# Storing a scan input's four parts in one transfer, and reordering two queues around the scan

## The edit

Each slot's bd high and low parts now go into one buffer of four interleaved parts per batch, and one transfer per batch stores them (two per slot in place of four). POOL writes both copies of a part in one instruction with 64 columns in place of 32. After the last turn, the late pair's x, C and decays are queued ahead of the early pair's bd. In the scan, the load of the decays is queued ahead of the first x, and POOL's copy of the decays comes ahead of the first bd spreads; in later chunks it keeps its place.

```diff
-        bd_high, bd_low = ([sb(f"{n}{s}", [S, EB, N_STATE], dt) for s in range(NS)] for n, dt in (("bd_high", f32r), ("bd_low", f32)))
+        bd_parts = [sb(f"bd_parts{s}", [S, EB, 4, N_STATE], f32r) for s in range(NS)]
...
                 def send_bd(i, pair):
                     for s in pair:
                         sp.wait_ge(bd_low_ok[s], i + 1)
-                        for part in range(4):
-                            half = bd_low[s][:, :, :] if part % 2 else bd_high[s][:, :, :].bitcast(f32)
-                            sp.dma_start(scan_rows(K["bd_d"], i, s, part), half).then_inc(bd_sent[s], 16)
+                        for e in range(EB):
+                            rows = K["bd_d"][bass.ds(i * 32, 32), :, :].rearrange("(q b) t c -> t q b c", q=4)[:, :, s * EB + e, :]
+                            sp.dma_start(rows, bd_parts[s][:, e, :, :].bitcast(f32)).then_inc(bd_sent[s], 16)
...
+                send(TURNS - 1, LATE)
                 send_bd(TURNS - 1, EARLY)
-                send(TURNS - 1, LATE)
                 send_bd(TURNS - 1, LATE)
...
+                def twice(v):
+                    return v[:, :, :].unsqueeze(2).to_broadcast([S, EB, 2, N_STATE])
+
                 def split_bd(n, pair):
                     for s in pair:
                         pool.wait_ge(bd_ok[s], n)
-                        pool.wait_ge(bd_sent[s], 64 * n)
+                        pool.wait_ge(bd_sent[s], 32 * n)
                         pool.sem_inc(bd_go[s], 1)
-                        pool.tensor_copy(bd_high[s][:, :, :], bd[s][:, :, :]).then_inc(bd_high_ok[s], 1)
+                        pool.tensor_copy(bd_parts[s][:, :, 0:4:2, :], twice(bd[s])).then_inc(bd_high_ok[s], 1)
                     for s in pair:
                         pool.wait_ge(bd_high_ok[s], n)
-                        pool.tensor_tensor(bd_low[s][:, :, :], bd[s][:, :, :], bd_high[s][:, :, :].bitcast(f32), ALU.subtract).then_inc(bd_low_ok[s], 1)
+                        pool.tensor_tensor(bd_parts[s][:, :, 1:4:2, :].bitcast(f32), twice(bd[s]), bd_parts[s][:, :, 0:4:2, :].bitcast(f32),
+                                           ALU.subtract).then_inc(bd_low_ok[s], 1)
...
                 sp.dma_start(bd_all[:, 0:STEPS, :], K["bd_d"][:, 0:STEPS, :]).then_inc(bd_loaded, 16)
+                sp.dma_start(decay[:, :, :], K["ad_d"].rearrange("(g b) s t -> (b s) g t", g=G)).then_inc(resident_in, 16)
                 load_x(sp, 0, 0)
-                sp.dma_start(decay[:, :, :], K["ad_d"].rearrange("(g b) s t -> (b s) g t", g=G)).then_inc(resident_in, 16)
...
                     ins.then_inc(c_ok[k], 1)
+
+                def keep_decay(c, k):
                     pool.tensor_copy(decay_now[k][:, :, :], decay[:, :, bass.ds(c * STEPS + k * HALF, HALF)]).then_inc(decay_ok[k], 1)
...
                         spread_c(c + 1, k)
+                        keep_decay(c + 1, k)
 
                 pool.wait_ge(bd_loaded, 16)
                 for k in range(2):
+                    keep_decay(0, k)
                     spread_bd(0, k)
                     spread_c(0, k)
```

More of the change, by code:

```diff
@@ L1273, in _ @@
                 for s in range(NS):
-                    for sent, n in ((xn_sent, 4), (bd_sent, 4), (c_sent, 1), (ad_sent, 1)):
+                    for sent, n in ((xn_sent, 4), (bd_sent, 2), (c_sent, 1), (ad_sent, 1)):
                         sp.sem_inc(sent[s], 16 * n)
```

## The computation

```python
xn = (xc - mu) / jnp.sqrt(var + 1e-05) * ln_g + ln_b
Bm, Cm, dt = jnp.split(xn @ W_xproj.T, 3, axis=-1)
dt = jnp.tanh(dt @ W_dt.T + b_dt) * 0.01
A = -jnp.tanh(A_log)
Ad = 1.0 + dt * A
Bd = Bm * jnp.minimum(jnp.linalg.norm(xn, axis=-1, keepdims=True), 1.0)

def step(h, inputs):
    ad, bd, xt, ct = inputs
    h = jnp.clip(h * ad[:, :, None] + bd[:, :, None] * xt[:, None, :], -10.0, 10.0)
    yt = jnp.einsum('bd,bdh->bh', ct, h)
    return (h, yt)
```

## Where the time went without the edit

| what | value |
|---|---|
| profiled execution's own time | 1721.26 us |
| span of its trace | 1719.5 us |
| PE busy | 1346.9 us (78%) |
| DVE busy | 1197.7 us (70%) |
| ACT busy | 758.6 us (44%) |
| POOL busy | 638.3 us (37%) |
| granted TensorE clock, mean | 0.903 |
| DMA, mean over the span | 60 GB/s |

### Its profile

How to read it: one execution, slowest core, us unless ns; L and a number is a source line. 1 busy time by engine, 2 the same in 40 slices (tenths; PEclk the granted TensorE clock), 3 DMA queues, 4 the chain that set the end, 5 groups by cost and what they waited for, 6 DMA issues and landing times. The chain is left out here.

```text
span 1719.5 us, 33075 instructions
## 1 busy us (share of the span) xinstructions
PE 1346.9 (78%) x10056; PEld 968.4 (56%) x10056; DVE 1197.7 (70%) x3112; ACT 758.6 (44%) x2595; POOL 638.3 (37%) x873
## 2 busy tenths in 40 slices
PE   4786877877848889999985566559999997884995
PEld 2665656666635566666664344325555555763774
DVE  3787777878746678888872877558888884443554
ACT  1443443433427668777872333323333322341441
POOL 0442433424411112212111455535454532655663
PEclk8998999999979999999997677669999997897998
DMA  5000000000069991000000133531111203112334
GB/s 181 1 0 1 0 0 0 0 0 0 0 141 204 204 207 18 0 0 0 0 0 16 52 109 114 150 96 68 52 71 49 73 25 102 40 38 68 82 88 156
DMA packets 136426, 103.34 MB, mean 60 GB/s; under 512 B 27142, under 2 KB 127498, under 8 KB 134050
## 3 DMA queue, kind: packets, MB, share of 16 engines
q1 hardware_dynamic: 131810, 93.98, 22.4%
q0 software_dynamic: 4544, 8.47, 1.5%
HBM read 43.63 MB, written 59.70 MB: 60 GB/s over the span
## 5 line engine op out<-in xcount | busy, mean ns | idle before, releaser
L428 POOL TENSOR_TENSOR scored<-lifted,is_type 128x512 f32<-128x512 f32 x64 | 81.3, 1271 | 302.5 <-ACT lifted L362 302.4
L939 ACT ACTIVATE weight<-PS,head_nmax 128x128 f32<-128x128 f32 x512 | 145.2, 385 | 17.1 <-DVE head_nmax L1072 17.1
L1811 PE MATMUL PS<-x3T,diag 128*128 128x256 f32 x512 | 143.3, 403 | 3.7 <-DVE x3T L1932 3.6
L1869 ACT ACTIVATE diag<-ident,decay 128x128 f32<-128x128 f32 x256 | 86.4, 393 | 109.1 <-PE PS L1811 84.8
L1925 DVE SCALAR_TENSOR_TENSOR grown<-x3T,decay_now,PS 128x256 f32<-128x256 f32 x256 | 111.6, 477 | 22.4 <-POOL decay_now L1757 7.4
L369 ACT ACTIVATE prob<-logit,neg_max 128x128 f32<-128x128 f32 x128 | 50.0, 392 | 174.5 <-DVE neg_max L482 174.5
L303 PE MATMUL PS<-ident,ac 128*128 128x128 f32 x512 | 72.6, 293 | 58.5 <-ACT v_tok L354 58.5
L1811 PEld LDWEIGHTS PS<-x3T,diag 128*128 128x128 f32 x512 | 90.2, 196 | 21.1 <-issue 4.1
L1932 DVE TENSOR_SCALAR x3T<-PS 128x512 f32<-128x512 f32 x128 | 88.3, 690 | 17.3 <-PE PS L1811 11.2
L1072 DVE TENSOR_REDUCE head_nmax<-PS 128x4 f32<-128x512 f32 x128 | 85.2, 679 | 21.3 <-PE PS L800 21.3
L303 PEld LDWEIGHTS PS<-ident,ac 128*128 128x128 f32 x512 | 60.5, 148 | 68.7 <-DVE ac L458 63.1
(11 more groups left out here) (343 smaller groups left out, 3725.7 us busy)
## 6 DMA issues: line engine op xcount, KB each, us to landing
rows_d<-no_row SPq DMA_DIRECT2D x7, 3640.0 KB, 43.2
x_part<-xn_d SPq DMA_DIRECT2D x16, 1024.0 KB, 4.7
xn_d<-xn_high SPq DMA_DIRECT2D x32, 256.0 KB, 2.7
xn_d<-xn_low SPq DMA_DIRECT2D x32, 256.0 KB, 3.1
xnT<-rows_d SPq DMA_DIRECT2D x78, 65.0 KB, 1.9
gateT<-y_d SPq DMA_DIRECT2D x16, 256.0 KB, 5.7
rows_d<-no_row SPq DMA_DIRECT2D x1, 3705.0 KB, 42.7
xT<-in_xT SPq DMA_DIRECT2D x1, 2048.0 KB, 9.9
```

The costliest lines, as they stand in the source:

```text
L428: pool.tensor_tensor(scored[s][:, :, 0:2, :], lifted[s][:, :, :, :], is_type[s][:, :, 0:2, :], ALU.mult)\
L939: ins = act.activation(weight[s][:, n, :], PS[:, 4 + 2 * s + r % 2, j * S:(j + 1) * S], ACT.Exp, bias=head_nmax[s][:, n:n + 1])
L1811: mm = pe.matmul(PS[:, bank(j, g), (g % 2) * DI:(g % 2 + 1) * DI], diag[:, j % DIAGS, g, :], state[(j - 1) % RING][:, g, :], start=False, ...
L1869: ins = act.activation(diag[:, j % DIAGS, g, :], ident[:, :], ACT.Copy, scale=decay[:, g, bass.ds(c * STEPS + j, 1)])
```

## Forecast, written ahead of the run

The prediction took the sync queue's in-order issues to bound the scan inputs' end, and the decay copy to delay the scan's start. Terms -5.5 - 2.5 + 0.3 = -7.7 us gave 1713.5 us, range 1707 to 1718.5.

## Timing with the edit

New time over old: 0.9936, so faster.

The changed kernel took 1709.65 us (median of four runs, 1707.01 to 1710.87) against 1722.07 us for the kernel before (1719.18 to 1722.93). The ratio is 0.9936, with a 95% interval of 0.9915 to 0.9956: 11.0 us less, between 7.6 and 14.6 (the two medians by themselves are 12.4 apart). The profiled execution took 1708.65 us, its span is 1706.9 us, its mean granted TensorE clock 0.908.

A forecast was written before the change was run, and what follows sets the result against it.

The forecast's parts named there:

- The tail is as long as the queue takes to issue: End of the scan inputs: the sync queue issues transfers in order, so fewer issues and earlier x end it 6.8 us earlier.
- Of these 6.8 the sum took 5.5: End of the scan inputs: 5.5 us counted, since a transfer with twice the pieces may not be issued as quickly.
- The splits with 64 columns cost under 1 us: Earlier turns of the scan inputs: POOL's wider splits add under 1 us; the sum has +0.3.
- The scan's start gives 2.5 us: Scan's first steps: the decay copy first removes DVE's 7.44 us wait; 2.5 us taken, between nothing and up to 6.
- the better outcome: Scan's start: if POOL's run does not hold DVE's clip again, PE's outputs start up to 6 us earlier.
- The suspicion that POOL's run held the clip: Scan's start: the state's second clip took 4.35 us, until POOL's spreads ended; if held again, the 7.4 us give nothing.

## Review

### Why the prediction was right, and which term it mis-sized

The gain has two causes of nearly the same size. The larger is the order of one small copy: with GpSimd's copy of the decays ahead of the first spreads, and nothing else changed, the kernel took 1712.53 us against 1720.64 (7.9 us less, 5.3 to 10.3), where the whole change brought 11.0. In the trace of the whole change the scan is 7.5 us shorter by it. The other is the shorter tail of the scan inputs, 6.5 us in that trace. The two parts add up to 14 us there; stretches ahead of them were 2 us longer in that profile, 1.2 of it in code that wasn't changed. Run one at a time, the copy order, the single transfers (5.2 us less) and the order of the last turn's stores (2.1 less) add up to 15.2 us against 11.0 for all of them; the intervals overlap, and no run shows that the parts work against each other. The forecast, 7.7 us less (1713.5), had the direction and both places right, and its range held the time; the sum was short, mostly by one term.

- **The tail is as long as the queue takes to issue. Right.** The prediction read the gap between the last compute and the scan's first instruction as the sync queue's issues in order. It reckoned 6.8 us: 4.1 for eight fewer issues, and 2.7 for a start some 4.6 us earlier, less a wait for the low half of x. GpSimd's idle time there fell from 14.25 to 7.70 us, 6.55 less. With one transfer per batch alone it fell by 3.3, with x queued ahead of bd alone by 3.0. Had the transfers set the length, the same bytes and pieces in fewer transfers would have given nothing.
- **Of these 6.8 the sum took 5.5, since a transfer of twice the pieces might be issued more slowly. Too careful by 1 us.** The large one takes 0.53 us of the queue, the small one 0.51; its landing took 1.9 us instead of 1.7. The Trainium skill, in "DMA: Bandwidth & Descriptors", under "Issuing engines are not separate DMA queues", calls the sequencer's time to start a transfer usually small relative to the transfer. Here one issue takes 0.51 us, nearly a third of the 1.7 us from issue to landing; and as the transfers overlap while the issues follow one another, eight small stores take the queue 4 us, longer than any one of them is under way.
- **The splits with 64 columns cost under 1 us, 0.3 in the sum. Right.** With one transfer per batch and the wider splits alone, the stretch from the first input matmul to the last silu grew from 152.5 to 152.6 us. With the whole change it was 153.3; where the rest comes from was not found.
- **The scan's start gives 2.5 us. This is the term that was mis-sized: it measured 7.5.** The prediction gave it two outcomes, nothing if GpSimd's run of spreads held the vector engine's clip of the state (the last instruction of a scan step) again and up to 6 us if not, and took a value between them; for where between them it gave no reason. The clip was held for 0.3 us at most (0.73 us instead of 4.35, and 0.42 when nothing is in its way), since it now came in the last 0.45 us of the first run of spreads; the clips of the next steps, beside the second run, took 0.42 and 0.85 us. So 5.4 us were there by the first output matmul, near the 6 of the better outcome. What the prediction left out is the clock: with the copy last, TensorE stood idle for 3.42 and 2.22 us and stayed at the lower level for 17 us after its first matmul; with the copy first it was at full clock after 5.6. The first two steps of outputs, 3.74 and 2.90 us long with the copy last, took 2.06 and 2.07, and by the last clip this was worth another 2.1 us.
- **The suspicion that POOL's run held the clip was right.** With the copy left last and GpSimd only made to wait, before its second run of spreads, until that clip was done, the clip took 0.42 us and the kernel 1714.73 us, 5.5 less (2.9 to 8.1). So of the scan's 7.5 us, 4.3 can be had without touching the wait of 7.4 us that the copy order removes. The hold lasted a little longer than the prediction read: GpSimd's eight bd spreads ended at 1142.96 and its four C spreads at 1144.02, the clip at 1144.30. The Trainium skill, in "SBUF — State Buffer", under "Who interferes with whom", says that of a vector instruction in one of its two-port modes, which tensor_scalar can enter, and a GpSimd instruction, the one that issues first blocks the other for its whole length. The traces agree that the clip can be blocked beside GpSimd's spreads, but the hold lasted 3.9 us beyond the clip's 0.42, while each spread takes 0.58, so the measurement goes further than one instruction.
- **The load of the decays ahead of the first x, to which the prediction gave no term, gave nothing that the traces show.** With the copy order alone the scan's stretch is as short (281.7 us against 281.4 with the whole change); the block of loads took 9.1 us before, 9.4 after. It was not run by itself.

### What to carry to other kernels

Where a phase ends with many small transfers on one queue, count its issues after the compute ends. Here they took the queue about half a microsecond each, up to 0.75 for the large ones, and another 2.4 to 2.6 us passed before the next phase's first instruction; merging transfers, or starting those that are ready, shortened the tail by about the issue time saved. A small copy that the first consumer of a phase needs belongs ahead of the long producers on its engine. An instruction that usually takes 0.4 us and shows 4 us beside another engine's run may be waiting for that engine, and pausing the engine for a trial tells. Here such a wait at a phase's start was paid twice, in itself and in a TensorE clock that rose later.

### What was not expected of the hardware

The clip meant here is the vector engine's last instruction of each scan step, which clips the state of the second pair of groups. It was held in every kernel of this study in which the first of these clips met GpSimd's second run of eight bd spreads: for 4.35 us in the kernel before, 4.17 with one transfer per batch alone, and 3.66 with only the order of the last turn's stores changed. The rows of the latter two:

```profile
1138.04 4.17 DVE L1943 TENSOR_SCALAR x3T<-grown 128x512 f32<-128x512 f32 x1
```

```profile
1135.51 3.66 DVE L1935 TENSOR_SCALAR x3T<-grown 128x512 f32<-128x512 f32 x1
```

In each, the eight spreads beside it ran at the pace that they have with no clip beside them (4.65 to 4.66 us), and the clip ended only after them: in the last two while GpSimd was at its four smaller C spreads, which then took 1.37 and 1.38 us instead of 1.09, and in the kernel before at the small decay copy behind these, which took 0.41 us instead of 0.21. The same holds, in small, where the copy comes first: there the first clip met the end of the first run and ended 0.3 us after it, in 0.73 us with the whole change and 0.74 with the copy order alone.

All later clips got through. With GpSimd made to wait for the first clip, the second took 0.79 us beside eight spreads that took 4.84; with the whole change, clips of 0.42 and 0.85 us fell into a run of 5.08, and no other clip of the scan took more than 0.90. So in these six traces only the scan's first clip stays shut out over several spreads, until all eight are done, and never a later one; the 0.3 us of the two kernels with the copy first are no more than a single spread of 0.58 us could cause. Why that is so was not settled by these runs. That it was the clip's first execution is not enough, as with GpSimd idle the first clip took 0.42 us.
